# In each step of the attention loop, TensorE's first-pass tile is put ahead of its second-pass tile

## The edit

In the loop over the steps, the call of `first_pass` comes ahead of the call of `second_pass`. Nothing else is touched.

```diff
                     for n in range(UT):
-                        second_pass(u, n)
                         if u * UT + n + LEAD < UNITS * UT:
                             first_pass(u * UT + n + LEAD)
+                        second_pass(u, n)
                         for end in QUAD_END:
                             if end + WEIGH_AFTER == n:
                                 weigh(u, end)
```

## The program it belongs to

```python
h = layernorm(x) * (1 + ca) + sa
q, k, v = rope(h @ Wq.T), rope(h @ Wk.T), h @ Wv.T      # 16 heads of 16
w = softmax(where(causal, q @ k.T / sqrt(16), -inf))
x = x + ga * ((w @ v) @ Wo.T)
h = layernorm(x) * (1 + cb) + sb
top_v, top_i = top_k(h @ Wg + bg, 2)                    # 8 experts, 640 slots each
out_e = (silu(disp_e @ W1_e) * (disp_e @ W2_e)) @ W3_e
x = x + gb * sum(softmax(top_v) * out[top_i])
```

## The kernel as it stood

| | |
|---|---|
| time, median of 3 runs | 1216.74 us (1212.06 to 1216.89) |
| profiled execution: own time | 1217.33 us |
| profiled execution: span | 1215.6 us |
| busy TensorE (matmul) | 1034.8 us, 85% |
| busy VectorE | 757.6 us, 62% |
| busy ScalarE | 594.6 us, 49% |
| busy GpSimd | 488.4 us, 40% |
| mean granted TensorE clock | 0.933 of full speed |

### One profiled run, no edit

How to read it: one execution, slowest core, us unless ns; L and a number is a source line. 1 busy time by engine, 2 the same in 40 slices (tenths; PEclk the granted TensorE clock), 3 DMA queues, 4 the chain that set the end, 5 groups by cost and what they waited for, 6 DMA issues and landing times. The chain is left out here.

```text
span 1215.6 us, 19560 instructions
## 1 busy us (share of the span) xinstructions
PE 1034.8 (85%) x7015; PEld 645.4 (53%) x7015; DVE 757.6 (62%) x1677; ACT 594.6 (49%) x1165; POOL 488.4 (40%) x664
## 2 busy tenths in 40 slices
PE   6469998988988988988997989833999999999996
PEld 3242343433443433433432433322999999999996
DVE  5658676675787666787574876252754654654642
ACT  3216565554765654765563656512642543542530
POOL 4502255233646653636652557233042143043042
PEclk9679998988999998999898999965999999999998
DMA  4446332211214321313231211124453553553321
GB/s 147 137 124 200 104 119 88 77 42 36 85 42 149 117 73 36 85 40 115 98 84 38 77 63 32 39 80 130 135 106 83 151 119 75 147 119 79 87 44 22
DMA packets 83643, 110.15 MB, mean 91 GB/s; under 512 B 11596, under 2 KB 71387, under 8 KB 83546
## 3 DMA queue, kind: packets, MB, share of 16 engines
q1 hardware_dynamic: 63240, 74.88, 20.8%
q0 software_dynamic: 13888, 27.70, 10.1%
q10 hardware_dynamic: 6418, 6.33, 1.5%
HBM read 74.61 MB, written 37.25 MB: 92 GB/s over the span
## 5 line engine op out<-in xcount | busy, mean ns | idle before, releaser
L894 DVE TENSOR_REDUCE mx<-psS 128x1 f32<-128x512 f32 (+3 forms) x608 | 380.2, 658 | 185.0 <-PE psS L1219 97.9
L746 ACT ACTIVATE ring<-psT 128x512 f32<-128x512 f32 (+1 forms) x608 | 333.4, 576 | 235.6 <-PE psT L1232 230.5
L1232 PE MATMUL psT<-stk 98*128 98x512 bf16 (+3 forms) x768 | 233.5, 340 | 40.8 <-ACT ring L746 22.4
L1216 PE MATMUL psS<-stk 96*128 96x512 bf16 (+3 forms) x768 | 244.0, 343 | 27.7 <-DMA stk<-scr 21.2
L1575 PE MATMUL psH<-dT,w_hi 128*128 128x320 f32 x1024 | 233.9, 313 | 1.5 <-DVE dT L1640 1.5
L674 POOL TENSOR_SCALAR_AFFINE_SELECT ring<-ring 128x128 f32<-128x128 f32 (+2 forms) x352 | 119.8, 355 | 218.5 <-ACT ring L746 215.7
L1232 PEld LDWEIGHTS psT<-stk 98*128 98x128 bf16 x768 | 68.0, 98 | 228.2 <-ACT ring L746 149.2
L1255 PE MATMUL psO<-ring,va 128*32 128x512 f32 (+7 forms) x1536 | 169.6, 514 | 9.8 <-POOL ring L674 5.7
L1575 PEld LDWEIGHTS psH<-dT,w_hi 128*128 128x128 f32 x1024 | 174.7, 190 | 2.0 <-issue 1.9
L1538 POOL DMA_INDIRECT out<-eo,place x40 | 62.6, 1564 | 245.5 <-DVEq L1684 238.2
L1575 PE MATMUL psH<-dT,w_lo 128*128 128x320 f32 x512 | 158.7, 310 | 0.0
(11 more groups left out here) (169 smaller groups left out, 1262.2 us busy)
## 6 DMA issues: line engine op xcount, KB each, us to landing
ring<-in_w SPq DMA_DIRECT2D x48, 512.0 KB, 4.0
stk<-scr SPq DMA_DIRECT2D x64, 192.0 KB
scr<-parts POOLq DMA_DIRECT2D x12, 768.0 KB, 4.2
stk<-scr SPq DMA_DIRECT2D x64, 128.0 KB
disp<-attnT ACTq DMA_DIRECT2D x8, 660.0 KB
dx<-disp SPq DMA_DIRECT2D x8, 660.0 KB, 6.1
stk<-scr SPq DMA_DIRECT2D x64, 64.0 KB
out<-x_rows SPq DMA_DIRECT2D x4, 1024.0 KB, 7.9
```

The costliest lines, as they stand in the source:

```text
L746: nc.scalar.activation(prob[:, (u * UT + n) % NPROB, 0:w], psT[:, n % 2, 0:w], ACT.Exp, scale=DK ** -0.5).then_inc(exp_done, 1)
L894: v.tensor_reduce(mx[:, s, heads[0]:heads[0] + nh, i], psS[:, k % NS, 0:w * nh].rearrange("p (h w) -> p h w", h=nh), AX.X, ALU.max).then_i ...
L1216: ins = mm(out, stk[0:MROW, s, 0, h, P * i:P * (i + 1)], stk[0:MROW, s, 1, h, a:e], start=True, stop=not diag)
L1232: ins = mm(out, stk[:, s, 1, h, P * j:P * (j + 1)], stk[:, s, 0, h, a:e], start=True, stop=True)
```

## A guess before measuring

TensorE was taken to set the attention loop's pace (busy 324.6 of 362.0 and 290.61 of 333.0 us). Terms -2.8 + 1.6 + 4 gave about +3 us at worst, partly hidden, so about +1: 1218 us, range 1207 to 1228.

## Timing with the edit

The kernel now needs 0.83% less time.

The changed kernel takes 1206.89 us (1202.61 to 1209.58) beside 1216.89 us for the kernel before, in seven runs each: ratio 0.9917, with a 95% interval of 0.989 to 0.9943. It is about 10 us faster.

What follows compares the result with a forecast made beforehand.

Steps and rivals of the forecast that it cites:

- the order is the same but for a rotation: Attention loop: same work lies between successive tiles of each pass, so the 22.4 us of second-pass waits for ScalarE stay.
- The prediction's rival: Attention loop: 17 waits for ScalarE filled by first-pass tiles, 6.8 us, plus 2.8 us, no loss: 1207 us; chance 0.2.
- The gain at the maxima's row: Second-pass tiles waiting for the maxima's row have one first-pass tile more done before: 7 x 0.40 = 2.8 us gained.
- The loss at the stacked operands' loads: First-pass tiles waiting for stacked operands have one tile of each pass less in between: 2 waits, at most 1.6 us lost.
- The loss at the causal mask: Weighing has four first-pass tiles between instead of five: 10 waits for GpSimd's mask each grow up to 0.40 us, 4 us lost.

## Afterwards

### Why the prediction was wrong

The forecast was 1218 us and no difference that matters, with 1207 to 1228 us; measured were 1206.89 us beside 1216.89 us and, in a repetition, 1202.76 us beside 1215.54 us.

The main cause of the measured outcome: TensorE took its tiles in program order, and a second-pass tile that had to wait for another engine held up a first-pass tile that was ready. With the first-pass tile ahead, the idle time before second-pass tiles fell from 40.8 to 35.4 us. As other waits grew, all of TensorE's idle time in the attention loop fell by 2.8 us only; the other 9.0 us that the loop grew shorter are shorter busy time for the same instructions. Most of that is, by an estimate, the clock, which fell to half less often: TensorE's work at half clock in the loop went from 57.1 us to 43.7 us, and to 43.9 us in a second trace of the changed kernel, which is worth up to 6.7 us. In repeated runs on one chip 142.5 instead of 156.1 us per execution passed at half clock, by an estimate worth 5 to 7 of 12.6 us. That idle time brings on half clock is shown by matmuls of no use put into the waits for the maxima's row, ahead of a second-pass tile: they lowered the time at half clock from 156.1 to 143.3 us (four) and 138.5 us (eight). What this is worth in time was not measured by itself: with the four the kernel took 1210.67 us beside 1214.4 us, which is not told from no change, and with the eight 1217.93 us.

Point by point:

- That the order is the same but for a rotation, so that waits for ScalarE stay at 22.4 us, was the step that failed. It holds for a wait whose cause is the last tile itself, since the same work lies between two second-pass tiles. It fails for a wait that ends at a time set elsewhere. The longest ones are of this kind: ScalarE has a cast ahead of the exponential, and the cast waits 5.43 us for GpSimd. There one tile more is done before the stall, and it shrank from 5.06 to 4.70 us, as did the two others of its length. All waits for ScalarE fell from 22.4 to 19.1 us. The prediction's rival, that isolated stalls are filled by one tile each, gave 1207 us. It had the direct part of the mechanism right, but counted 17 stalls where 10 could be filled (the other 7 are in the last unit, which has almost no first-pass tiles), gave each 0.40 us, and left out the clock; that its 9.6 us agree with the measured 10 us is luck.
- No term of the sum was for the clock; this is the larger omission. The windows before the change showed a mean clock of 0.96 and 0.94 in the loop, and not what lies behind these means: stretches at 0.50 behind stalls, such as one of 3.42 us behind a stall of 2.65 us. A term of 5 to 7 us, beside the shorter waits, takes the time out of the 0.5% (6.1 us) that the forecast called no difference.
- The gain at the maxima's row, 2.8 us by seven waits of 0.40 us, had the right mechanism: the seven waits fell from 16.6 to 13.4 us. What it left out is an eighth wait, of 1.75 us, that is new with the change, so that 15.2 us remain. With the new order only in the step of these waits (step 11 of each unit, where the second-pass tile needs the second half of the maxima's row) they fell to 13.3 us, and the kernel was 3.3 us faster (ratio 0.9974, 0.9953 to 0.9995).
- The loss at the stacked operands' loads, at most 1.6 us, was 0.5 us (21.2 to 21.7 us in two waits).
- The loss at the causal mask, 4 us, did not come: 5.7 us in 10 waits became 6.0 us in 10. What was given back stood elsewhere: first-pass tiles waited 1.1 us more for VectorE (6.3 to 7.4 us), and turns of another stage 1.6 us more for GpSimd (3.4 to 5.0 us).

Where the gain lies was narrowed by taking the new order in some of a unit's 38 steps alone: step 11 gave 3.3 us, all other steps together 7.0 us (ratio 0.9951, 0.9931 to 0.9972), and the eleven steps that hold the shortened stalls 8.0 us (0.9934, 0.991 to 0.9957). The whole change gave 4.8 us more than the eleven steps by the medians, 3.6 us by the means, so about a third of the gain lies in the other 27 steps. There the idle time ahead of second-pass tiles does not shrink further (35.1 us with the eleven steps, 35.4 us with all). The clock gives 2 to 3 us of this third by the same estimate; whether there is more to it stays open.

### What to carry to other kernels

Where an engine works through two streams in order, put the item that is surely ready ahead of the one that may wait; a count of the work between two items of one stream misses this, so look at what ends each wait, and ask whether that event moves with the stream or not. Price a TensorE stall with the granted clock in the windows right behind it, because the work after the stall can lose time too: here 3.42 us at half clock stood behind a stall of 2.65 us. When a change of order moves the time by less than a per cent, compare the mean clock of repeated runs before explaining it from one pair of traces.

### What the runs showed of the hardware that was not expected

TensorE's half clock came behind short stalls between dense work: in the kernel before, behind one of 2.65 us (3.94 of 4.06 us busy ahead of it, all of 0.89 us behind it, then 3.42 us at half clock) and, 0.37 us after its end, behind one of 1.62 us:

```profile
745.70:747.32 1.62, 0.05 (x1) 0.00 (x0) 1.14 (x2) 0.36 (x1) 1.53 (x5) 1.00 0.08 28
747.32:747.69 0.37, 0.32 (x4) 0.16 (x8) 0.00 (x0) 0.00 (x0) 0.29 (x1) 1.00 0.00 0
747.69:751.10 3.41, 3.41 (x19) 1.40 (x12) 0.85 (x2) 1.19 (x2) 3.10 (x8) 0.51 0.07 24
```

In the changed kernel one of 2.05 us had none behind it, so the length of the stall alone does not decide. Adding 16.5 us of matmuls of no use into TensorE's waits cost nothing measurable (ratio 0.9982, 0.9954 to 1.001), with 12.8 us less at half clock. The runs of one and the same kernel on one chip spread from 1209.75 to 1221.99 us, and their time followed their clock, from 0.94 in the fastest to 0.932 in the slowest.
